# A new order of all pieces and eleven more warming matmuls in a two-layer transformer kernel

## The chip, the cores and the metric

The kernel runs on eight cores of one Trainium2 chip, all at once and without talking to each other. The time is in microseconds (us) on the device, of the slowest core. Each core has five engines that run their own instruction streams and wait for one another by semaphores: TensorE (PE in the profile; PEld is its loading of weights), VectorE (DVE), ScalarE (ACT), GpSimd (POOL) and SyncE (SP), which here only issues transfers.

## The reference

Two transformer layers act on x of 4 × 512 tokens with 256 channels and 16 heads of 16 channels, in float32. In outline:

```python
# layer 0: modulated by ada = silu(cond) @ ada_w.T + ada_b, cut into g1, g2, s1, s2, sh1, sh2
h = _ln(x) * (1.0 + s1) + sh1
q, k, v = split(h @ qkv_w.T + qkv_b);  q, k = rope(q), rope(k)
x = x + (softmax(q k / sqrt(16)) v @ proj_w.T + proj_b) * g1
h2 = _ln(x) * (1.0 + s2) + sh2
x = x + (gelu(h2 @ fc1_w.T + fc1_b) @ fc2_w.T + fc2_b) * g2
# layer 1: RMS norm, shift and scale from swiglu(cond @ w_t1 + b_t1) @ w_t2 + b_t2
h = _rmsnorm(x, g1) * (1.0 + scale1) + shift1
x = x + _mha(h)                    # the same attention with another rope
h = _rmsnorm(x, g2) * (1.0 + scale2) + shift2
x = x + _swiglu(h @ w_fc + b_fc) @ w_fo + b_fo
```

## The kernel before

Each core makes the output of one half (256 tokens) of one batch row. Layer 1 needs the keys and values of the whole row, so layer 0 is computed for both halves on each core; layer 1 has queries of the own half only, and its keys come in two halves.

Attention goes in twelve steps n of four heads: 0 to 3 are the own half in layer 0, 4 to 7 the other half, 8 to 11 layer 1. A step has these pieces. `peaks` (TensorE, line 857) makes scores only for their maxima, which `reduce` (VectorE, line 1172) takes, four to a step: 1024 wide in layer 0, and 512 wide in layer 1, where the maxima over each half of the keys are taken apart (`half_top`, then `top`). The row of maxima is put into the query tile by a small transfer, so that `scores` (TensorE, line 878) comes out with the maximum subtracted. `exp` (ScalarE, line 1525), `values` (TensorE, line 936), transposes and a division follow, and after two steps a projection (`project`, line 948). Before attention stand the norm's statistics, the transpose (`turn`, TensorE, line 796), the modulation, the projections to K and Q (`qk`, line 809) and V (line 821), the rope (`take`, `cosine`, `sine`, `rotate`, `high`, `low`) and the spreading of heads (`scatter`, TensorE, line 839, and `place`). After it comes the MLP, `up` (line 975) and `down` (line 998), with weights and activations split into a high and a low part of a reduced float format. The vectors of modulation come from matmuls `mod_0`, `net_1`, `net_2` (line 742) and `column` (line 761).

`warm` (line 735) is a matmul of a tile of zeros, `calm`, 128 × 512. Its result is read by nobody. It is there so that TensorE is not idle.

PSUM has a ring of six banks, in three pairs, for most results of TensorE; which bank a piece gets, and whose reading it must wait for, `places()` works out from the order.

What sets the order: `ORDER` is a table that gives each piece a number; every engine runs its pieces by rising number, and each piece waits on semaphores for those it needs. `USUALLY` and `ELSEWHERE` say which engine runs a piece that could run on several. `LOADS` and `load_w` are the transfers, all on SP's one queue and in its order: a load waits on SP until its target is free. The weights of the MLP come in pieces of 256 KB to two staging tiles (`stage`), so `load_w` of piece c waits for the low part (`low_w`) of piece c − 2. The weights of layer 1's projections (load `w1`, 1024 KB into `wf`) overwrite those of `net_2` and wait for it.

## Time and profile before

| what | us |
|---|---|
| three runs | 203.04, 203.01, 201.53; median 203.01 |
| profiled execution | 203.01 |
| span of its slowest core (core 5) | 201.2 |
| spans of all cores | 198.8 to 201.2 |
| TensorE, VectorE, ScalarE, GpSimd busy on core 5 | 174.9, 148.0, 104.5, 60.8 |

The profile is of one execution. A span goes from a core's first instruction to its last; the rest of the execution's time lies around it. An engine's busy time counts its arithmetic instructions, not those that issue transfers. The granted clock is the share of full speed that TensorE's matmuls had in a stretch.

### The profile page before, as it was taken

Reading aid. Unit: us, or ns where it says so; the run is one execution under the profiler, and the core shown is the slowest. Engines: PE = TensorE matmul, PEld = TensorE weight load, DVE = VectorE, ACT = ScalarE, POOL = GpSimd, SP = SyncE. Lnnn points to the kernel's source line nnn. Section 1 sums busy time; section 2 is a strip of 40 time slices with the busy share of each in tenths; the row PEclk is TensorE's granted clock in tenths of the full one; section 3 lists DMA queues with packets and bytes.
Section 4 is the critical chain, followed back from the end, with each engine's and each line's share of the span. In section 5 each row is a group of like instructions: output and inputs, shape, how many; then the busy total and the mean of one; then the engine's idle time right before and its main releaser. Section 6 shows DMA issues by size and latency. Waiting matters only on the chain.

```text
span 201.2 us, 4226 instructions; the slowest of 8 cores (198.8 to 201.2 us)
## 1 busy us (share of the span) xinstructions
PE 174.9 (87%) x1559; PEld 121.4 (60%) x1559; DVE 148.0 (74%) x297; ACT 104.5 (52%) x151; POOL 60.8 (30%) x68
## 2 busy tenths in 40 slices
PE   7688889888989999999976999968799988969993
PEld 5466644454434454887745988745455544649993
DVE  3669957899989877955477299897969998662652
ACT  2015850446957758978215567135675479052440
POOL 0410075374542301393134630225213020220500
PEclk9999997999999999999999999999969999999999
DMA  5899143502035100001026000003101303000001
GB/s 135 146 259 330 69 119 96 179 1 56 1 106 209 57 4 0 0 4 52 5 41 272 0 3 0 0 4 106 41 18 54 96 11 108 0 3 0 0 3 52
DMA packets 6628, 13.29 MB, mean 66 GB/s; under 512 B 1488, under 2 KB 2000, under 8 KB 6352
## 3 DMA queue, kind: packets, MB, share of 16 engines
q1 hardware_dynamic: 6608, 13.02, 22.1%
q8 instruction: 13, 0.21, 0.4%
q14 instruction: 7, 0.06, 0.1%
HBM read 12.70 MB, written 0.26 MB: 64 GB/s over the span
## 4 chain that ended last, share of the span: by engine, by line
PE 51%; DVE 16%; issue 15%; ACT 7%; POOL 6%; DMA 2%; DVEq 0%; ACTq 0%; POOLq 0%
PE ring L975 9%; PE ps_o L936 8%; DVE top L1172 8%; PE ps_b L998 7%; PE ring L857 6%; PE ring L839 4%; PE ring L878 4%; ACT pr L1525 4%; PE ring L809 4%; DVE half_top L1172 2%; DMA xs<-in_x 2%; PE ring L821 2%; PE ring L771 2%; POOL rstd L1697 1%; POOL wl L1752 1%
## 5 line engine op out<-in xcount | busy, mean ns | idle before, releaser
L1525 ACT ACTIVATE pr<-ring 128x1024 f32<-128x1024 f32 x48 | 47.7, 1024 | 24.0 <-PE ring L878 21.7
L1172 DVE TENSOR_REDUCE top<-ring 128x2 fp32r<-128x1024 f32 (+1 forms) x48 | 48.0, 1040 | 7.2 <-PE ring L857 6.9
L1752 POOL TENSOR_TENSOR wl<-stage,wh 128x512 fp32r<-128x512 f32 x15 | 19.7, 1319 | 51.8 <-DVE wh L1373 42.2
L857 PE MATMUL ring<-kt,qt 64*128 64x512 f32 (+1 forms) x128 | 24.2, 410 | 5.8 <-DVE half_top L1172 2.0
L936 PE MATMUL ps_o<-pr,va 128*17 128x256 f32 x384 | 27.2, 387 | 1.0 <-ACT pr L1525 0.8
L878 PE MATMUL ring<-qt,kt 64*128 64x256 f32 x192 | 21.7, 318 | 1.9 <-ACT pr L1525 0.7
L857 PEld LDWEIGHTS ring<-kt,qt 64*128 64x128 f32 x128 | 11.3, 186 | 19.7 <-issue 5.2
L878 PEld LDWEIGHTS ring<-qt,kt 64*128 64x128 f32 x192 | 14.7, 190 | 11.9 <-issue 4.4
L735 PE MATMUL ring<-calm 128*128 128x512 f32 x53 | 19.2, 477 | 2.1 <-DVE calm L1021 1.5
L809 PE MATMUL ring<-hf,wf 128*128 128x256 f32 x56 | 13.1, 383 | 2.0 <-ACT hf L1462 1.3
L975 PE MATMUL ring<-hh,wh 128*128 128x256 f32 x64 | 13.4, 291 | 1.6 <-DVE hh L1281 1.6
L936 PEld LDWEIGHTS ps_o<-pr,va 128*17 128x17 f32 x384 | 8.4, 96 | 10.4 <-issue 5.6
L1697 POOL TENSOR_TENSOR rstd<-rstd,minus_half 128x2 f32<-128x2 f32 (+1 forms) x9 | 5.8, 651 | 28.8 <-DVE rstd L1110 18.4
L735 PEld LDWEIGHTS ring<-calm 128*128 128x128 f32 x53 | 10.9, 218 | 5.2 <-DVE calm L1021 1.5
L1474 ACT ACTIVATE raw<-ring,col 128x256 f32<-128x256 f32 x14 | 5.9, 471 | 14.6 <-PE ring L809 14.6
L809 PEld LDWEIGHTS ring<-hf,wf 128*128 128x128 f32 x56 | 10.3, 190 | 4.3 <-issue 1.9
L975 PE MATMUL ring<-hh,wl 128*128 128x256 f32 x64 | 12.7, 280 | 0.0
L998 PE MATMUL ps_b<-wl,act_h 128*128 128x256 f32 x48 | 12.5, 294 | 0.0
L1172 DVE TENSOR_REDUCE half_top<-ring 128x2 fp32r<-128x512 f32 x16 | 10.5, 686 | 2.5 <-PE ring L857 2.5
L998 PE MATMUL ps_b<-wh,act_h 128*128 128x256 f32 x48 | 11.9, 281 | 0.0
L975 PEld LDWEIGHTS ring<-hh,wh 128*128 128x128 f32 x64 | 9.9, 188 | 2.7 <-DVE hh L1281 2.1
L975 PEld LDWEIGHTS ring<-hh,wl 128*128 128x128 f32 x64 | 9.8, 188 | 0.0
(141 smaller groups left out, 311.3 us busy)
## 6 DMA issues: line engine op xcount, KB each, us to landing
stage<-in_w_split SPq DMA_DIRECT2D x20, 256.0 KB, 3.3
pr<-in_w_ada SPq DMA_DIRECT2D x3, 512.0 KB, 8.6
wf<-in_w_f SPq DMA_DIRECT2D x4, 256.0 KB, 8.7
wf<-in_w_t SPq DMA_DIRECT2D x1, 1024.0 KB, 5.7
wf<-in_w_f SPq DMA_DIRECT2D x1, 1024.0 KB, 5.8
row<-in_rows SPq DMA_DIRECT2D x1, 640.0 KB, 6.0
qt<-top_t SPq DMA_DIRECT2D x40, 1.0 KB
xs<-in_x SPq DMA_DIRECT2D x2, 256.0 KB, 6.3
```

What stands on the lines that cost most here:

```text
L735: nc.tensor.matmul(place("warm", i), calm[:, 0:P], calm[:, :], start=True, stop=True).then_inc(signal["pe", "warm"], 1)
L809: last = nc.tensor.matmul(bank[:, f * TH:(f + 1) * TH], w[:, k, c:c + P], hf[:, k, tokens(h)], start=(k == 0), stop=(k == KC - 1))
L839: last = nc.tensor.matmul(to, sel[rows, part, a, first:first + P], src[rows, slot, f, :], start=(n == 0), stop=(n == 3))
L857: last = nc.tensor.matmul(found[:, e, :], qt[rows, qh, g, a, t * P:(t + 1) * P], kt[rows, g, a, keys_of(u, c)], start=True, stop=True)
L878: last = nc.tensor.matmul(pair[:, e, s * TH:(s + 1) * TH], kt[rows, g, a, t * P:(t + 1) * P], qt[rows, qh, g, a, :], start=True, stop=True)
L936: last = nc.tensor.matmul(ps_o[32 * h:32 * h + HD + 1, n % 2, :], va[:, t, QUAD * g + h, :], pr[:, 2 * pr_pair(n, tp) + h // 2, h % 2, s, ...
L975: last = nc.tensor.matmul(dst, wp[:, k, c:c + P], hp[:, k, tokens(h)], start=(first and k == 0), stop=(hp is hl and k == KC - 1), skip_gro ...
L998: last = nc.tensor.matmul(ps_b[:, t * C:(t + 1) * C], ap[:, slot, s, t * P:(t + 1) * P], wp[:, f, :], start=(f == 0 and t == 0 and wp is w2l),
L1172: nc.vector.tensor_reduce(to.rearrange("p (e c) -> p e c", e=2)[:, :, a * TT + t], found_of(n, m, c), AX_X, ALU.max, negate=True).then_inc ...
L1525: nc.scalar.activation(pr[:, 2 * pr_pair(n, tp) + a].rearrange("p e s t -> p e (s t)"), pair_of("scores", n, m)[:, :, :], ACT.Exp, scale=SCALE
L1697: nc.gpsimd.tensor_tensor(rstd[:, s], rstd[:, s], minus_half[:, 0:TT if p == BOTH else 1], ALU.pow).then_inc(signal["pool", "root"], 1)
L1752: nc.gpsimd.tensor_tensor(wl[:, chunk_at(c)], stage[c % NSTAGE][:, :], wh[:, chunk_at(c)].bitcast(F32), ALU.subtract).then_inc(signal["poo ...
```

## The change

No function changes. `NWARM` goes from 53 to 64, `LOADS` is in another order, `ELSEWHERE` has other engines for some twenty pieces, and every number of `ORDER` is new. Lines of functions move down by two.

```diff
-NWARM = 53
+NWARM = 64
...
-LOADS = ("x0", "cond", "ada0", "col", "eye", "k0", "x1", "q0", "trig0", "trig1", "proj0", "ada1", "ada2",
-         "row_v", "v0", "grow", "t1", "row", "t2", "w1")
+LOADS = ("x0", "cond", "ada0", "col", "eye", "k0", "x1", "trig0", "q0", "ada1", "v0", "trig1", "ada2", "t1",
+         "row_v", "proj0", "grow", "row", "t2", "w1")
...
-    **{("cosine", *at): "pool" for at in ((0, 0, 1), (1, 1, 0))},
+    **{("cosine", *at): "pool" for at in ((0, 0, 1),)},
...
-    **{("low_w", *at): "dve" for at in ((10,), (11,), (15,), (16,), (19,))},
-    **{("modulate", *at): "dve" for at in ((0, 0, 0, 2), (0, 1, 0, 2), (0, 1, 1, 2), (1, 0, 1, 0))},
-    **{("output", *at): "pool" for at in ((1,), (7,))},
-    **{("place", *at): "dve" for at in ((1, 0, 0, 1), (1, 1, 1, 1))},
+    **{("low_w", *at): "dve" for at in ((0,), (8,), (9,), (10,), (14,), (18,))},
+    **{("modulate", *at): "dve" for at in ((0, 0, 0, 2), (0, 1, 0, 2), (1, 0, 0, 2), (1, 0, 1, 0), (1, 1, 0, 1))},
+    **{("output", *at): "pool" for at in ((1,), (3,), (5,), (9,))},
+    **{("place", *at): "dve" for at in ((0, 0, 0, 1), (0, 1, 1, 1), (0, 0, 1, 1), (1, 1, 0, 1), (1, 0, 0, 1))},
+    **{("rescale", *at): "pool" for at in ((8,), (11,))},
...
-    ("pe", "warm"): (1, 2, 3, 4, 6, 7, 11, 13, 14, 15, 16, 21, 24, 27, 35, 38, 46, 51, 57, 67, 81, 85, 94, 128,
...
+    ("pe", "warm"): (1, 2, 3, 4, 5, 6, 7, 8, 9, 21, 31, 33, 34, 81, 99, 103, 130, 135, 153, 157, 164, 392, 393,
...
```

What the table does is seen in the instruction streams. Each row below is one kind of instruction in a row, with its line, its tiles and how many stand together.

**The opening, TensorE.** Before, from the first instruction to the second projection of K (`hf` by `wf`; `eye` by `xn` is a transpose, `calm` a warming piece):

```order
L735 MATMUL ring<-calm 128x512 x14
L742 MATMUL ring<-pr,val 32x128 x8
L761 MATMUL ring<-eye,lifted 128x4
L796 MATMUL ring<-eye,xn 128x128 x4
L735 MATMUL ring<-calm 128x512 x2
L809 MATMUL ring<-hf,wf 128x256 x8
```

Now:

```order
L737 MATMUL ring<-calm 128x512 x9
L744 MATMUL ring<-pr,val 32x128 x8
L737 MATMUL ring<-calm 128x512
L763 MATMUL ring<-eye,lifted 128x4
L798 MATMUL ring<-eye,xn 128x128 x4
L737 MATMUL ring<-calm 128x512 x3
L811 MATMUL ring<-hf,wf 128x256 x4
L798 MATMUL ring<-eye,xn 128x128 x4
```

Nine warming pieces open the program in place of fourteen, and between K and Q (four matmuls each, eight together before) now stands the transpose of the other half. The value projection of the own half and `net_1` also stand ahead of the first `peaks` now, and behind some of them before.

**Between the layers, TensorE**, from `net_2` (`wf` by `thin`) to the projections of layer 1. Before:

```order
L742 MATMUL ring<-wf,thin 32x256 x8
L761 MATMUL ring<-eye,lifted 128x4 x2
L735 MATMUL ring<-calm 128x512 x4
L796 MATMUL ring<-eye,xn 128x128 x4
L735 MATMUL ring<-calm 128x512 x3
L796 MATMUL ring<-eye,xn 128x128 x4
L975 MATMUL ring<-hh,wh 128x256 x2
...
L809 MATMUL ring<-hf,wf 128x256 x8
```

Now:

```order
L744 MATMUL ring<-wf,thin 32x256 x8
L737 MATMUL ring<-calm 128x512 x5
L763 MATMUL ring<-eye,lifted 128x4 x2
L737 MATMUL ring<-calm 128x512 x6
L798 MATMUL ring<-eye,xn 128x128 x4
L737 MATMUL ring<-calm 128x512
L798 MATMUL ring<-eye,xn 128x128 x4
L737 MATMUL ring<-calm 128x512 x2
L811 MATMUL ring<-hf,wf 128x256 x8
L977 MATMUL ring<-hh,wh 128x256 x2
```

K and Q of layer 1 stand ahead of the first `up` of the other half's MLP, and fourteen warming pieces stand where seven stood. On SP's queue three more weight pieces stand ahead of the load `w1` (`wf<-in_w_f 128x2048`) and two behind it as before; GpSimd has no `low_w` any more ahead of the roots of the new statistics, and `cosine` of K has gone from GpSimd to VectorE.

**Layer 1, VectorE**, around the residual of the second half of layer 0 (`xs<-ps_b,xs`). Before:

```order
L1172 TENSOR_REDUCE half_top<-ring 128x2 x3
L1273 TENSOR_TENSOR xs<-ps_b,xs 128x256
L1172 TENSOR_REDUCE half_top<-ring 128x2
L1202 STREAM_TRANSPOSE half_top_t<-half_top 128x32
L1103 BN_STATS stats_t<-xs 128x6
L1106 BN_AGGR mv<-stats_t 128x2
L1113 TENSOR_SCALAR rstd<-mv 128x1
L1116 TENSOR_TENSOR rstd<-rstd,mv 128x1
L1273 TENSOR_TENSOR xs<-ps_b,xs 128x256
```

Now:

```order
L1174 TENSOR_REDUCE half_top<-ring 128x2 x3
L1204 STREAM_TRANSPOSE half_top_t<-half_top 128x32
L1174 TENSOR_REDUCE half_top<-ring 128x2 x2
L1275 TENSOR_TENSOR xs<-ps_b,xs 128x256 x2
L1105 BN_STATS stats_t<-xs 128x6
L1108 BN_AGGR mv<-stats_t 128x2
L1115 TENSOR_SCALAR rstd<-mv 128x1
L1118 TENSOR_TENSOR rstd<-rstd,mv 128x1
```

Eleven maxima of layer 1 stand ahead of the residual, where seven stood, and its two parts follow each other.

Elsewhere: in layer 0 all maxima now come before the first half's residual and MLP (before, `up` and `down` stood between the scores of steps 6 and 7). Among the last sixteen maxima there are five warming pieces in a row between two `peaks`, and VectorE has lost a `low_w` and a `high_w`. In the last MLP the order was four `up`, four `down` and is now up, up, down, up, up, down, down, down; one warming piece in place of four stands ahead of its second transpose, and three in place of one behind it.

## Rows read from the trace of the kernel before

**Rows 1.** The page's first part, core 5: engine, busy us (share of span), instructions.

```profile
PE 174.9 (87%) x1559; PEld 121.4 (60%) x1559; DVE 148.0 (74%) x297; ACT 104.5 (52%) x151; POOL 60.8 (30%) x68
```

**Rows 2.** Listing of the cores: span, mean granted clock.

```profile
core 5: 201.2 us, clock 0.981
core 6: 198.8 us, clock 0.999
```

**Rows 3.** Windows of core 5: start:end, length, busy by engine, clock, DMA share, GB/s.

```profile
29.40:33.20 3.80, 3.80 (x8) 1.26 (x10) 2.67 (x6) 0.00 (x0) 1.02 (x1) 0.55 0.59 201
145.00:149.50 4.50, 4.39 (x56) 3.00 (x60) 2.47 (x4) 2.16 (x3) 0.00 (x0) 0.62 0.21 61
```

**Rows 4.** Timeline of TensorE, core 7: start, us, engine, line, operation, [idle before, releaser].

```profile
1.46 6.17 PE L735 MATMUL ring<-calm 128*128 128x512 f32 x14 [1.46 <-DVE calm L1021]
7.95 0.65 PE L742 MATMUL ring<-pr,val 128*32 128x128 f32 x16 [0.32 <-DMA pr<-in_w_ada]
```

**Rows 5.** Timeline of TensorE, core 6, opening.

```profile
10.63 1.97 PE L809 MATMUL ring<-hf,wf 128*128 128x256 f32 x8 [0.76 <-DVE hf L1389]
```

**Rows 6.** Timeline of VectorE, core 6, opening and layer 0.

```profile
14.10 0.74 DVE L1127 TENSOR_SCALAR xn<-xs,mv,rstd 128x256 f32<-128x256 f32 x2 [0.82 <-POOL rstd L1697]
...
41.04 6.87 DVE L1172 TENSOR_REDUCE top<-ring 128x2 fp32r<-128x1024 f32 x6
...
68.67 0.42 DVE L1250 TENSOR_TENSOR scaled<-lanes,rden 128x256 f32<-128x256 f32 x1
```

**Rows 7.** Windows of core 6; busy by PE, PEld, DVE, ACT, POOL.

```profile
41.00:77.20 36.20, 32.23 (x348) 16.49 (x352) 31.70 (x46) 26.26 (x29) 12.76 (x12) 1.00 0.21 60
77.20:100.10 22.90, 22.74 (x230) 17.52 (x234) 13.82 (x27) 14.73 (x20) 9.09 (x7) 1.00 0.05 13
...
146.30:161.00 14.70, 13.56 (x119) 7.62 (x120) 13.95 (x27) 8.70 (x15) 2.52 (x2) 1.00 0.19 56
```

**Rows 8.** Chain that ended last, core 6: start, us, what.

```profile
66.42 1.42 PE ps_o L936 x24
...
79.27 3.04 PE ring L975 x24
...
86.98 0.67 PE ring L878 x8
87.65 3.03 PE ps_b L998 x24
```

**Rows 9.** Timeline of TensorE, core 6, between the layers.

```profile
99.09 1.02 PE L948 MATMUL ring<-wf,hf 128*128 128x256 f32 x4
...
109.10 3.61 PE L809 MATMUL ring<-hf,wf 128*128 128x256 f32 x16
```

**Rows 10.** Timeline of GpSimd, core 6, between the layers.

```profile
97.09 0.62 POOL L1673 TENSOR_TENSOR scaled<-lanes,rden 128x256 f32<-128x256 f32 x1 [3.81 <-DVE rden L1244]
...
103.41 1.51 POOL L1697 TENSOR_TENSOR rstd<-rstd,minus_half 128x2 f32<-128x2 f32 x2
...
111.99 1.80 POOL L1657 TENSOR_TENSOR turned<-raw,trig 128x512 f32<-128x512 f32 x1
```

**Rows 11.** Timeline of VectorE, core 6, layer 1.

```profile
129.35 0.41 DVE L1273 TENSOR_TENSOR xs<-ps_b,xs 128x256 f32<-128x256 f32 x1
...
146.31 0.69 DVE L1172 TENSOR_REDUCE top<-ring 128x2 fp32r<-128x512 f32 x1 [0.54 <-PE ring L857]
```

**Rows 12.** Timeline of SP's queue, core 6: when a transfer is issued.

```profile
101.17 0.33 SPq L686 DMA_DIRECT2D wf<-in_w_f  x1
```

**Rows 13.** Transfers of core 6 by line: KB each, median us from issue to landing.

```profile
wf<-in_w_f SPq DMA_DIRECT2D x4, 256.0 KB, 8.2
...
wf<-in_w_f SPq DMA_DIRECT2D x1, 1024.0 KB, 6.2
```

**Rows 14.** Timeline of TensorE, core 6, ahead of the last MLP.

```profile
171.74 2.63 PE L735 MATMUL ring<-calm 128*128 128x512 f32 x10
```

More of the change, by code:

```diff
@@ L368 @@
-    ("any", "high_h"): (307, 409, 706),
-    ("any", "low_h"): (308, 412, 707),
-    ("pe", "up"): (318, 320, 333, 335, 413, 421, 423, 433, 709, 711, 717, 720),
-    ("act", "hidden"): (324, 328, 337, 341, 416, 431, 432, 434, 710, 712, 721, 724),
-    ("any", "high_a"): (325, 344, 350, 362, 417, 445, 450, 465, 715, 718, 726, 729),
-    ("any", "low_a"): (340, 345, 366, 367, 418, 449, 452, 466, 716, 719, 727, 731),
-    ("pe", "down"): (346, 351, 378, 379, 439, 451, 461, 467, 723, 728, 730, 732),
@@ new lines @@
+    ("dve", "widen"): (19,),
+    ("pe", "mod_0"): (20, 45),
+    ("any", "lift"): (23, 53, 91, 391),
+    ("pe", "column"): (25, 85, 107, 401),
+    ("dve", "mod_0"): (26, 98),
+    ("pe", "gates"): (118,),
+    ("dve", "gates"): (128,),
+    ("pool", "gate_bias"): (255,),
+    ("pool", "gate_proj"): (206,),
+    ("pe", "net_1"): (84,),
+    ("dve", "net_1"): (121,),
+    ("act", "net_gate"): (241,),
+    ("dve", "net_gate"): (318,),
+    ("pe", "net_2"): (388,),
+    ("dve", "net_2"): (419,),
@@ new lines @@
+    ("dve", "stats"): (13, 38, 314, 396, 400, 500, 507, 692, 693),
+    ("pool", "root"): (17, 39, 315, 397, 403, 506, 508, 694, 702),
+    ("any", "rows"): (22, 41, 316, 409, 410, 510, 511, 695, 711),
+    ("pe", "turn"): (28, 42, 317, 411, 420, 513, 514, 708, 712),
+    ("any", "modulate"): (29, 44, 332, 414, 423, 516, 522, 709, 713),
+    ("any", "bias"): (272, 334, 360, 412, 654, 735),
+    ("pe", "qk"): (40, 43, 46, 66, 424, 425, 523),
+    ("any", "take"): (47, 48, 62, 75, 426, 431, 530),
@@ new lines @@
+    ("any", "output"): (218, 289, 349, 383, 663, 682),
+    ("dve", "back"): (270, 290, 350, 384, 670, 683),
+    ("pe", "project"): (295, 296, 386, 387, 686, 689),
+    ("dve", "residual"): (301, 389, 394, 498, 499, 690, 691, 745, 746),
+    ("any", "high_h"): (333, 418, 714),
+    ("any", "low_h"): (335, 429, 715),
+    ("pe", "up"): (336, 339, 340, 357, 430, 435, 442, 447, 720, 724, 728, 731),
+    ("act", "hidden"): (337, 341, 342, 369, 436, 437, 448, 458, 721, 727, 729, 737),
+    ("any", "high_a"): (343, 344, 363, 372, 446, 459, 460, 479, 723, 733, 734, 741),
```

131 lines of the change are left out of this document (54 added, 77 removed), and 30 rows, old and new, of the table ORDER.

## The prediction

> **What bounds the kernel now.** The page comes first [rows 1]: on the slowest core TensorE is busy 174.9 us of a span of 201.2 and VectorE 148.0, so no engine is full over the whole and each stage has its own limit. The profiled execution took 203.01 us, which is also the median of the three runs (201.53 to 203.04); 1.8 us of it lie around the span. The listing by core comes second [rows 2]: core 5 is the slowest (201.2, mean clock 0.981), core 6 the fastest (198.8, clock 0.999). Core 6 has no stretch at half clock between its opening and its last matmuls, so I walk the chain on core 6 and take what the clock costs core 5 as a term of its own. In core 5's two slow stretches [rows 3] the granted clock is 0.55 and 0.62: most of each at the lower level, 1.2 GHz in place of 2.4.
>
> The windows of core 6 [rows 7] show what sets the pace. From 41 to 77 us, attention of the first layer, TensorE is busy 32.23 of 36.20 and VectorE 31.70; the maxima on VectorE (six in 6.87 us [rows 6], 1.145 each) are what the rows of scores wait for. From 77 to 100 us TensorE alone is full (22.74 of 22.90). From 100 to 146 the work is a chain through all engines, and from 146 to 161 VectorE is nearly full (13.95 of 14.70).
>
> I call E1 the end of the last projection of the first layer: 99.09 plus 1.02 [rows 9], so 100.1 on core 6. The sum goes by stages.
>
> **(a) The clock, −1.2 us.** Core 5 is 2.4 us behind core 6 [rows 2], with two stretches [rows 3]. The change has eleven more warming matmuls: the chain between the layers gets fourteen in place of seven, layer-1 attention ten in place of four, and the second stretch (145 to 149 us) lies there; the first (29 to 33) lies among the first maxima, where seven stand in place of two. I do not expect all eight cores to be spared, so the slowest is taken to keep one of two: half of 2.4. Bounds: −2.4 (all spared) to +1.2 (a third one).
>
> **(b) Head, 0.** Fourteen warming matmuls open the program; nine will. On core 6 the first projection (K) starts at 10.63 us [rows 5], and the transpose for the other half waits for xn, ready at 14.84 [rows 6]. The changed order puts that transpose ahead of Q, and a value projection (1.97, as long as the row for K, with as many matmuls), a modulation product (0.65 [rows 4]) and net_1 (as many matmuls) ahead of the first maxima. They come some 1.4 us later by this, but the same 3.3 us of TensorE work stood between the first maxima before, so the ninth maximum (41.04 [rows 6]) comes when it did. Bounds: −1.2 (the moved work fits into the wait for xn) to +2.0 (Q, one unit of 1.97, now starts behind that wait and nothing makes it up).
>
> **(c) Layer-0 attention and its first MLP, +1.0.** The changed order does all maxima of the layer before the first half's residual and MLP. From 41.0 on VectorE has 24 maxima of 1.145 (27.5) and, as I estimate from its order, 6.4 of small pieces: 33.9 if packed. TensorE then still has four up pieces (two in 3.04), four down (two in 3.03), twelve value pieces (three in 1.42), eleven score pieces (two in 0.67) [rows 8], four projections of 0.8 to 1.0 [rows 9] and a transpose of half a microsecond: 25.2. Packed, E1 is 41.0 + 33.9 + 25.2 = 100.1, no change. With the share of idle time that VectorE has now in 41 to 77 us (4.5 of 36.2 [rows 7]) the 33.9 are 38.7, and E1 is 104.9, +4.8. I take +1.0, nearer the packed end, because TensorE's whole work in the two stages is 32.23 + 22.74 = 55.0, of which 29.8 are left for the first, against the 32.23 with which VectorE shares it today. Lower bound −1.0, from the estimate of the small pieces.
>
> The change also sends the outputs of steps 3, 5 and 9 and two rescalings to GpSimd. A piece of that size took 0.62 there [rows 10] and 0.42 on VectorE [rows 6]; I cost it at nothing, because VectorE sets the pace here and the value pieces of the next step cover the 0.20. The Trainium skill speaks against such a move ("GPSIMD Engine Reference", Engine selection: elementwise work on a tile belongs on VectorE, where GpSimd is about half as fast with two inputs). By that rule alone, with VectorE's time counted as free, the five moves cost 5 × 0.20 = 1.0, and the sum would stand 1.0 higher.
>
> **(d) Between the layers, +0.4 at the second half's residual.** Now the reciprocal root on GpSimd starts at 103.41 [rows 10], right behind a weight split that holds GpSimd; the change has no split there. K of layer 1 starts at 109.10 [rows 9], E1 + 9.0, behind an up piece; in the new order K and Q stand ahead of all ups. K then waits for its weights, whose load waits for net_2 on SP's queue: issued at 101.17 [rows 12], landing 6.2 later [rows 13], so E1 + 7.3 at the latest, −1.7 to −1.9. The cosine product of K moves from GpSimd (1.80 [rows 10]) to VectorE, which takes well under half of that: −0.5. But eleven instead of seven maxima now come before the second half's residual, + 4 × 0.69 = 2.8 (the windows' 146 to 161 us have sixteen of these half-size maxima and little else). Sum +0.4, with four more maxima done. Bounds: −0.6 (the four fit into waits) to +2.4 (the load lands two later).
>
> **(e) From that residual to the first maximum over the other half's keys, −1.8.** It is 129.35 to 146.31 now, 17.0 [rows 11]. Nine maxima stand in it and five will, −2.8 of VectorE's time, and both residuals and statistics stand back to back. What is left is the chain's own pieces through ScalarE, TensorE and VectorE, which I add up to about 15.2. Bounds: −2.5 to 0 (that chain already sets the 17.0).
>
> **(f) The last sixteen maxima, −1.0.** The stretch is 14.70 [rows 7]; VectorE loses a weight split and a cast in it, about 1.0 together. Five warming matmuls stand between two groups of scores there; ten took 2.63 [rows 14], so at worst 1.3 is added. Bounds −2.1 to +0.3.
>
> **(g) The end, −0.2.** The last transpose waits behind one warming piece in place of four (−0.4, part of it hidden); one down piece now stands between the ups and may stall on its gate, +0.2. Bounds −0.6 to +0.6.
>
> **Sum:** −1.2 + 0 + 1.0 + 0.4 − 1.8 − 1.0 − 0.2 = −2.8 from 203.0: **200.2 us**. One per cent, 2.0 us, is about what a measurement of this kernel can tell from no change.
>
> **Rivals.** *R1, denser: 198.0.* No core loses clock (another −1.2), and VectorE packs fully in (c) (another −1.0). For it: the added warming stands where the rows show the fall. Against it: VectorE idles 12% of the stretch from 41 to 77 us today, with the same three pairs of banks between it and TensorE. Chance 0.2.
>
> *R2, the weights land late: 202.2.* K's load has no slack any more. The 256 KB loads of the head took 8.2 [rows 13]; if this one does, K is 2.0 later and the gain of (d) is gone. For: in the new order a further three weight pieces are loaded ahead of it on the same queue. Against: they are requested before net_2 starts, and would mostly have landed. Chance 0.18.
>
> *R3, slower: 206.1.* The opening becomes too short for the clock. On core 7 the fourteen warming matmuls took 6.17 us, 0.44 each, where ten late in the program took 2.63; the sixteen matmuls behind them are fast at once (0.65) [rows 4, 14]. So the rise came when they were nearly through. Nine end at 1.46 + 9 × 0.44 = 5.4 us, with 2 us of nothing before the modulation product. If the projections then start at 1.2 GHz, the first is hidden behind the wait for xn, but the other three are not: 3 × 1.97 = +5.9. It decides from the point where 4.8 us of TensorE's work runs at the lower level, two and a half projections. Against it: with three warming pieces behind the first transpose TensorE is nearly always busy from 8 us on. That TensorE's default state is the throttled one and that activity releases it stands in the Trainium skill ("TensorE: Matmul & The Clock Gate", Part 1); core 7's opening agrees. Chance 0.12.
>
> My forecast has 0.5; its own range is 198.6 to 202.0. That the change does not do what it says is no rival, as the instruction orders show it.
>
> **Range and chances.** From below R1, 197.2, to 203.8, where (c) comes at nearly its upper bound; that holds R2 and leaves out R3. Faster by over 1% (under 201.0): 0.7 of the forecast's 0.5 and nearly all of R1, 0.55. Slower by over 1%: R3, 0.12. Within 1%: 0.33.
>
> **What would show it.** (a) at most one stretch under full clock on the slowest core after 20 us; (b) the ninth maximum at 40 to 42 us; (c) E1 at 100 to 102; (d) K of layer 1 at E1 + 7.2, released by its load; (e) 15.2 from residual to maximum; (f) 13.7 for the sixteen maxima. I am wrong if E1 passes 104, if the projections before 20 us take 3.7 each, or if the stages (d) to (f) together gain less than a microsecond.

## The result, and the profile after

The changed kernel took 213.83 us (median of four runs, 212.83 to 216.2) against 203.02 for the kernel before beside it: a ratio of 1.051, 95% interval 1.047 to 1.056. It is five per cent slower; the forecast was 200.2 and the range ended at 203.8. (Ratios here and below compare only executions that were not lengthened by a lower granted clock on some cores, which leaves two of the seven of e13_back, whose seven go from 207.87 to 216.88, and four of the seven of e14_back_warm; in the experiments told as batch 3 the kernel before itself took 211.2, so that no ratio from there is used.)

The page of the profiled execution (214.33 us) begins, for its slowest core, core 1:

```profile
span 212.5 us, 4255 instructions; the slowest of 8 cores (206.1 to 212.5 us)
...
PE 187.6 (88%) x1570; PEld 129.8 (61%) x1570; DVE 150.1 (71%) x299; ACT 101.5 (48%) x145; POOL 61.6 (29%) x72
```

TensorE, with eleven matmuls more than in [rows 1], is 12.7 us longer busy. VectorE is 2.1 us longer busy, with two instructions more: the line to keep in mind, as not all of this busy time will turn out to be work. The listing of the cores (span, mean granted clock) answers [rows 2]:

```profile
core 1: 212.5 us, clock 0.938
...
core 5: 207.1 us, clock 0.965
core 6: 208.5 us, clock 0.959
core 7: 206.1 us, clock 0.975
```

Every core is slower than every core before, and core 6, once free of half clock, has a mean of 0.959. By the stages of the prediction core 6 stands as follows; the last column is a mended kernel of the last batch, e15_load_again, told below. All are read from timelines: the start of the ninth maximum, the end of the last layer-0 projection (E1), the start of K of layer 1, the first residual of the second half, the first maximum over the other half's keys (`top`), the end of the last maximum, the start of the last MLP's first `up`, the end of its last `down`.

| core 6 | before | forecast | after | e15 |
|---|---|---|---|---|
| ninth maximum starts | 41.04 | 41.0 | 41.46 | 41.32 |
| E1 | 100.1 | 101.1 | 101.4 | 99.5 |
| E1 to K of layer 1 | 9.0 | 7.2 | 9.2 | 6.9 |
| E1 to the residual | 29.2 | 29.6 | 33.1 | 29.3 |
| residual to first `top` | 17.0 | 15.2 | 15.3 | 15.3 |
| sixteen maxima, first start to last end | 14.6 | 13.7 | 17.3 | 14.0 |
| last projection's end to `up` | 6.0 | not priced apart | 7.2 | 6.2 |
| `up` to the last `down`'s end | 17.3 | not priced apart | 19.8 | 17.3 |

So the loss lies at three places: between the layers, among the last sixteen maxima, and in the last MLP. On other cores there is a fourth, the first MLP: E1 is 104.7 on core 1.

**What happens there.** Between the layers, VectorE of core 6 (timeline; start, us, engine, line, operation, names, shapes, count, [idle before, releaser]):

```profile
105.87 1.87 DVE L1132 TENSOR_SCALAR xn<-xs,rstd 128x256 f32<-128x256 f32 x2 [0.26 <-POOL rstd L1699]
...
107.92 0.20 DVE L1088 SCALAR_TENSOR_TENSOR mod<-small,col 128x2 f32<-128x2 f32 x1
108.04 0.15 DVE L1086 COPY mod<-small 128x2 f32<-128x2 f32 x1
108.11 1.25 DVE L1088 SCALAR_TENSOR_TENSOR mod<-small,col 128x2 f32<-128x2 f32 x1
```

The same instruction, with 128 × 2 elements, takes 0.20 us and, started 0.19 us later, 1.25. GpSimd of core 6 in the same stretch:

```profile
105.03 0.80 POOL L1699 TENSOR_TENSOR rstd<-rstd,minus_half 128x2 f32<-128x2 f32 x1 [0.80 <-DVE rstd L1118]
105.80 1.26 POOL L1709 TENSOR_TENSOR xs<-xs,row 128x512 f32<-128x512 f32 x1
...
108.07 1.27 POOL L1754 TENSOR_TENSOR wl<-stage,wh 128x512 fp32r<-128x512 f32 x1
```

The long `mod` starts 0.04 us after GpSimd's weight split (`low_w`, L1754) and ends at 109.36; the split ends at 109.34. The two `xn` start 0.07 after the sum with the bias (`bias`, L1709) and last as long as its 1.26 plus 0.6. **VectorE is held until GpSimd's piece is over**, and the profile counts the time that it is held as busy: no idle time and no releaser stand there. TensorE of core 6 is the one that shows the wait:

```profile
107.79 0.66 PE L798 MATMUL ring<-eye,xn 128*128 128x128 f32 x4 [1.23 <-DVE xn L1132]
108.20 0.71 PE L737 MATMUL ring<-calm 128*128 128x512 f32 x2
110.60 5.38 PE L811 MATMUL ring<-hf,wf 128*128 128x256 f32 x16 [1.68 <-DVE hf L1391]
```

It idles 1.23 and 1.68 us, and then runs K and Q in 5.38 where [rows 9] has 3.61: the granted clock has fallen. The windows of core 6 (length, busy by PE, PEld, DVE, ACT, POOL, then the clock) put numbers on it; the second answers the third of [rows 7]:

```profile
110.60:115.70 5.10, 5.10 (x17) 4.21 (x17) 1.41 (x3) 0.00 (x0) 0.00 (x0) 0.67 0.13 43
149.80:167.20 17.40, 16.12 (x108) 9.77 (x105) 12.31 (x24) 7.19 (x12) 4.55 (x4) 0.80 0.11 31
```

The first MLP shows the same on core 7: `xn` on VectorE, GpSimd's two pieces, and TensorE's transpose:

```profile
79.36 2.62 DVE L1129 TENSOR_SCALAR xn<-xs,mv,rstd 128x256 f32<-128x256 f32 x2 [0.81 <-POOL rstd L1699]
...
79.29 1.27 POOL L1709 TENSOR_TENSOR xs<-xs,row 128x512 f32<-128x512 f32 x1
80.53 1.31 POOL L1754 TENSOR_TENSOR wl<-stage,wh 128x512 fp32r<-128x512 f32 x1
...
82.13 0.63 PE L798 MATMUL ring<-eye,xn 128*128 128x128 f32 x4 [1.93 <-DVE xn L1129]
```

Two `xn` in 2.62 us where the pair in [rows 6] took 0.74: one is held by each of GpSimd's pieces. And the last MLP of core 6, with the weight split `low_w.19` behind the roots and `act_l` near the end:

```profile
182.15 1.34 DVE L1132 TENSOR_SCALAR xn<-xs,rstd 128x256 f32<-128x256 f32 x1 [0.44 <-POOL rstd L1699]
...
199.91 1.78 DVE L1310 TENSOR_TENSOR xs<-xs,row 128x512 f32<-128x512 f32 x1
...
182.09 1.26 POOL L1754 TENSOR_TENSOR wl<-stage,wh 128x512 fp32r<-128x512 f32 x1
...
199.74 1.40 POOL L1741 TENSOR_TENSOR act_l<-sines,act_h 128x512 fp32r<-128x512 f32 x1 [5.84 <-DVE act_h L1301]
...
183.55 0.44 PE L798 MATMUL ring<-eye,xn 128*128 128x128 f32 x2 [1.55 <-DVE xn L1132]
...
186.12 0.63 PE L977 MATMUL ring<-hh,wh 128*128 128x256 f32 x2
```

TensorE waits 1.55 us, and soon after a pair of `up` matmuls takes 0.63, where at full clock a pair takes 0.40 (same core, from 116.05 us on). Over all eight cores the durations are of two kinds with nothing between: `xn` (L1129) 48 times 0.40 to 0.42 and 16 times 1.35 to 1.36; `mod` eight times 0.20 and eight times 1.25. So these are not rare disturbances but part of the order.

What is not held: VectorE's maxima, whose source is PSUM. Four and five of them, while GpSimd works through whole pieces beside them:

```profile
126.57 2.49 DVE L1174 TENSOR_REDUCE half_top<-ring 128x2 fp32r<-128x512 f32 x4 [0.35 <-PE ring L859]
149.86 3.08 DVE L1174 TENSOR_REDUCE top<-ring 128x2 fp32r<-128x512 f32 x5 [2.46 <-PE ring L859]
...
127.01 1.28 POOL L1741 TENSOR_TENSOR act_l<-val,act_h 128x512 fp32r<-128x512 f32 x1 [2.10 <-ACT act_h L1603]
...
151.06 1.27 POOL L1754 TENSOR_TENSOR wl<-stage,wh 128x512 fp32r<-128x512 f32 x1 [11.86 <-ACT wh L1587]
```

0.62 us each, no more than in [rows 11]. The Trainium skill states this as a rule ("SBUF — State Buffer", Who interferes with whom): VectorE and GpSimd share a pair of ports to SBUF that the first to start holds for its whole instruction, and the other waits. By the same section an instruction of VectorE with two inputs in SBUF contends with a GpSimd piece that reads SBUF, one in a mode that uses both pairs of ports contends with GpSimd too, and a reduction never does. The trace agrees: 0.20 against 1.25 for `mod`, which has two inputs in SBUF, 0.41 against 1.35 for `xn`, which has one (that it runs in such a mode no row shows), and the maxima unchanged.

Which pieces are held can be counted, over all cores of ten of the traces (before, after, e1 to e4, e7, e13, e15, e16), from those of VectorE that started inside a GpSimd piece over 128 × 512. Every one with two inputs in SBUF was held (`xs<-xs,row` 24 times, 1.78 for 0.68), and so was every `xn` (128 times) and every cast within SBUF (65 times). None that reads PSUM was: a sum with one input in PSUM and one in SBUF (`held<-ps_o,held`) took 0.42 all 48 times, a cast out of PSUM (`qt<-ring`) 1.22 all 25 times, both as with GpSimd idle. Nor was a transpose within SBUF (`lanes<-held`, 56 times 0.44). The other way round GpSimd is held: in the kernel before, on all eight cores, its `act_l` starts 0.03 us behind a sum of VectorE and takes 1.75 in place of 1.28. On core 6, VectorE, then GpSimd:

```profile
85.56 0.64 DVE L1308 TENSOR_TENSOR xs<-xs,row 128x512 f32<-128x512 f32 x1
...
85.59 1.75 POOL L1739 TENSOR_TENSOR act_l<-val,act_h 128x512 fp32r<-128x512 f32 x1 [0.36 <-DVE act_h L1299]
```

Why the old order had none of it at these places: there, two of these sums (`bias` after the MLPs' inputs) ran on VectorE, and behind the reciprocal roots (L1697) at these places GpSimd had pieces that had to wait for what VectorE makes from its `xn`. The change put `bias` or a weight split right behind the root. The root releases VectorE's `xn` and GpSimd's next piece at the same moment, and by the rows above GpSimd starts 0.06 to 0.07 us earlier. Elsewhere the old order had held pieces too; the part on why the prediction was wrong comes back to them.

### The profile page after: what moved, and what is told of

Read it like the earlier page. It is cut to its first block and busy times, and to the rows that moved or that the text cites. A ratio compares the mean times of both kernels' runs of the same rounds, so it can differ in the third digit from the quotient of the medians.

```text
span 212.5 us, 4255 instructions; the slowest of 8 cores (206.1 to 212.5 us)
## 1 busy us (share of the span) xinstructions
PE 187.6 (88%) x1570; PEld 129.8 (61%) x1570; DVE 150.1 (71%) x299; ACT 101.5 (48%) x145; POOL 61.6 (29%) x72
## 5 line engine op out<-in xcount | busy, mean ns | idle before, releaser
L859 PE MATMUL ring<-kt,qt 64*128 64x512 f32 (+1 forms) x128 | 25.5, 421 | 4.1 <-ACT qt L1508 0.7
L1754 POOL TENSOR_TENSOR wl<-stage,wh 128x512 fp32r<-128x512 f32 x14 | 17.9, 1276 | 33.8 <-ACT wh L1587 20.8
L737 PE MATMUL ring<-calm 128*128 128x512 f32 x64 | 25.2, 499 | 2.6 <-DVE calm L1023 1.5
L880 PEld LDWEIGHTS ring<-qt,kt 64*128 64x128 f32 x192 | 14.9, 194 | 11.2 <-DVE top L1174 4.5
L737 PEld LDWEIGHTS ring<-calm 128*128 128x128 f32 x64 | 13.5, 225 | 8.3 <-issue 2.0
L811 PE MATMUL ring<-hf,wf 128*128 128x256 f32 x56 | 15.5, 430 | 2.2 <-DVE hf L1391 1.7
L977 PE MATMUL ring<-hh,wh 128*128 128x256 f32 x64 | 14.7, 315 | 0.8 <-DVE hf L1391 0.8
L977 PE MATMUL ring<-hh,wl 128*128 128x256 f32 x64 | 14.0, 304 | 0.0
L1587 ACT ACTIVATE wh<-stage 128x512 fp32r<-128x512 f32 x14 | 8.8, 628 | 8.2 <-DMA stage<-in_w_split 8.2
L1000 PE MATMUL ps_b<-wl,act_h 128*128 128x256 f32 x48 | 12.6, 296 | 0.0
L977 PEld LDWEIGHTS ring<-hh,wh 128*128 128x128 f32 x64 | 11.1, 211 | 1.7 <-issue 1.4
L798 PE MATMUL ring<-eye,xn 128*128 128x128 f32 x28 | 5.8, 327 | 6.3 <-DVE xn L1132 2.8
```

What stands on the lines that cost most here:

```text
L737: nc.tensor.matmul(place("warm", i), calm[:, 0:P], calm[:, :], start=True, stop=True).then_inc(signal["pe", "warm"], 1)
L811: last = nc.tensor.matmul(bank[:, f * TH:(f + 1) * TH], w[:, k, c:c + P], hf[:, k, tokens(h)], start=(k == 0), stop=(k == KC - 1))
L859: last = nc.tensor.matmul(found[:, e, :], qt[rows, qh, g, a, t * P:(t + 1) * P], kt[rows, g, a, keys_of(u, c)], start=True, stop=True)
L880: last = nc.tensor.matmul(pair[:, e, s * TH:(s + 1) * TH], kt[rows, g, a, t * P:(t + 1) * P], qt[rows, qh, g, a, :], start=True, stop=True)
L977: last = nc.tensor.matmul(dst, wp[:, k, c:c + P], hp[:, k, tokens(h)], start=(first and k == 0), stop=(hp is hl and k == KC - 1), skip_gro ...
L1000: last = nc.tensor.matmul(ps_b[:, t * C:(t + 1) * C], ap[:, slot, s, t * P:(t + 1) * P], wp[:, f, :], start=(f == 0 and t == 0 and wp is w2l),
```

## Experiments

The theory: pieces of GpSimd placed behind the roots hold VectorE's next pieces on the path, and TensorE, idle meanwhile, comes back at half clock. Rivals: the shorter opening, the weights' load, and the new order as such.

**Undoing the collisions, place by place (batch 1).** No engine choice changes; GpSimd's order does, and with it the place of one weight piece on ScalarE and of one sum on VectorE.

```
e1_first_mlp  GpSimd  -low_w.6, root, bias, low_w.7, low_a
                      +low_w.6, bias, root, low_a, low_w.7
e2_between    GpSimd  -root, bias, pick, low_w.11, low, low, low_a
                      +root, low_w.11 (later, by its high part), low, pick; bias behind low_a
e3_last_mlp   GpSimd  -root, root, low_w.19, low_a
                      +low_w.19, root, root; bias (on VectorE) behind low_h
e4_all        the three together
```

> The changed kernel, with two GpSimd pieces of the first half's MLP moved: the bias product of the other half goes ahead of the root of the statistics, and low_w.7 behind the first low_a, so that neither runs while VectorE makes the normalised rows. Theory P (an elementwise product on GpSimd holds VectorE's SBUF products until it ends, and TensorE, idle meanwhile, loses its clock): the rows take 0.7 in place of 2.6 us, the stretch at half clock around 80 to 87 us goes on most cores, and the time is 1.9 to 3.6 below the changed kernel's 213.8, 210.2 to 211.9. Rival W (the clock falls for want of warming pieces there, whatever VectorE does): the wait of TensorE stays about as long, time within 0.8 of 213.8.

> The changed kernel, with GpSimd's bias product of the second MLP moved behind its first low_a, pick behind the low part of K, and the cast of weight piece 11 on ScalarE behind the cast of the activations, so that GpSimd is idle while VectorE makes the rows and the modulation between the layers. Theory P: rows 0.7 in place of 1.9 and the last modulation piece 0.2 in place of 1.25; the projection of layer 1 comes 7.0 after E1 in place of 9.15, the stretch at half clock at 110 us goes; 2.2 to 4.0 below 213.8, 209.8 to 211.6. Rival L (the load of the projection's weights, not VectorE, ends that wait): the projection stays at E1 + 8.5 or later, time within 1.0 of 213.8.

> The changed kernel, with low_w.19 on GpSimd put ahead of the roots of the last statistics instead of behind them, and the last bias product on VectorE put ahead of the MLP's activations. Theory P: the rows 0.35 in place of 1.35, the wait of TensorE for the second transpose 0.5 in place of 1.55, the half clock in the first two up pieces goes on most cores; 1.0 to 3.0 below 213.8, 210.8 to 212.8. Rival O (the new order of up and down is what costs the end): the time from the first up to the end stays 18.3 or more, time within 1.0 of 213.8.

> The moves of the three kernels before together. Theory P: they add up, 5 to 9 below 213.8, 204.8 to 208.8; what stays above 203 is the opening's half clock and the order of the last MLP. Rival W: the clock falls in other places instead and less than half of the separate gains adds up, above 210.

Measured, beside 202.82 for the kernel before: 207.98 (ratio 1.023, 1.017 to 1.029), 210.43 (1.029, 1.021 to 1.038), 210.82 (1.036, 1.028 to 1.043), and 203.65 for all three (1.0055, 1.0009 to 1.0102). Each place is worth microseconds, the three together 10.2 of the 10.8 that the change had lost, more than the 5 to 9 expected; singly they sum to 12.3, as the first gave 5.9 for at most 3.6 expected. In the traces each edit mends its own place on all eight cores and leaves the other two as they were: from the 25th maximum to the first `up` 18.0 us in e1 (19.8 to 21.9 in the changed kernel), K at E1 + 6.9 in e2 (9.1 to 9.2), 6.2 from the last projection to `up` in e3 (7.2). The stretch at half clock right behind the place is gone with it on all cores. On core 1 of the changed kernel the stretch from the 25th maximum to the first `up` is 21.9 us and from there to E1 19.0; in e1 they are 18.0 and 17.2. That is 5.7, of which about 0.8 is not this place's: from 97 to 104 us core 1 has a granted clock of 0.81, and core 2, with the same but no half clock there, takes 18.0 from `up` to E1 as well.

**Putting a collision into the kernel before (batch 2).** `bias` of the second half goes to GpSimd, right behind the roots of layer 1, and the `xn` behind these (`rows`, L1130) goes from ScalarE to VectorE, both as the change has them.

```
e8_inject  = the kernel before  VectorE  -bias  +rows
                                GpSimd   root, root, +bias, low_h
                                ScalarE  -rows
```

> The kernel before, with one collision put in: the bias product of the second MLP goes from VectorE to GpSimd, right behind the roots between the layers, and the rows of layer 1 go from ScalarE to VectorE, as the changed kernel has them. Theory P: these rows take 1.9 in place of 0.7, TensorE waits 1.2 longer between the layers and more cores lose clock there; 0.8 to 3.0 above the kernel before (202.8), 203.6 to 205.8. Rival L (K waits for its weights or its place behind an up piece anyway): hidden, within 0.6 of it.

Measured: 204.41 (1.010, 1.004 to 1.016), +1.5 us. On core 0, VectorE, GpSimd, then TensorE:

```profile
104.79 1.70 DVE L1130 TENSOR_SCALAR xn<-xs,rstd 128x256 f32<-128x256 f32 x2
...
104.80 1.28 POOL L1707 TENSOR_TENSOR xs<-xs,row 128x512 f32<-128x512 f32 x1
...
106.64 1.08 PE L796 MATMUL ring<-eye,xn 128*128 128x128 f32 x4 [0.50 <-DVE xn L1130]
```

The first of the two `xn` is held (1.44 of the 1.70 us); by the records it starts 0.01 us ahead of GpSimd's piece, so at that distance they do not tell who is first. The transpose then takes 1.08 where 0.66 is usual, and K starts at E1 + 10.5 to 11.2, where before it was 9.0 to 9.6 on seven cores. `rows` moved to VectorE without the sum behind the roots was not run. Two moved pieces make, in the old order, the effect that most of the loss of the new one consists of.

**The wait or the clock? (batch 3 and 4).** In e9_warm the collisions stay and twenty warming pieces fill the waits.

```
e9_warm  TensorE  +6 warm ahead of the first MLP's transpose, +5 ahead of K of layer 1,
                  +4 and +5 ahead of two more transposes
```

> The changed kernel with no piece of any other engine moved, and twenty more warming matmuls in the waits in which its clock falls: six ahead of the transpose of the first MLP, four and five around the last transpose between the layers, five ahead of the last transpose of all. Rival W (the clock is all of the loss): it comes near the fourth kernel, 203.5 to 206. Theory P (VectorE held by GpSimd makes the waits, and the clock's fall is a second price behind them): the rows still take 2.6, 1.9 and 1.35, the waits of 1.9, 1.2, 1.05 and 1.0 us stay, only the clock's part comes back: 2.5 to 5.5 below 213.8, 208.3 to 211.3.

It took 213.55, but in batch 3, so the time expected is not tested. On its core 7 the mean clock is 1.0 and `xn` of the first MLP is still 2.66: the wait stays without any fall of the clock, which thus follows from it and doesn't cause it. The price was divided in batch 4, on the mended kernel e16_spread_again (below): e13_back puts the collisions back there, e14_back_warm adds the twenty warming pieces.

```
e13_back       = e16_spread_again - the edits of e1, e2, e3
e14_back_warm  = e13_back + the twenty warming pieces of e9_warm
```

> The kernel with the six single warming pieces, and the five GpSimd pieces back where the change had put them, in front of VectorE's. This prices the collisions whole on a kernel whose other faults are mended. Collision theory: +8 to +10 over the kernel without them, thus 207 to 210; xn pieces of 1.2 to 1.4 us each on VectorE, half clock behind them. Rival (the ten us taken back earlier came half from the other faults, which the same edits happened to hide): +3 to +5, 203 to 205.

> The kernel with the collisions back, and twenty warming pieces in the waits that they cause (six and four ahead of transposes, five ahead of K of layer 1, five ahead of the second transpose of the last MLP). This divides the price: what is left over the kernel without collisions is the wait itself plus the warming pieces' overhang. If half the price is the clock: +4 to +6 over the kernel without collisions, clock at 0.99 or more on most cores. If nearly all is the wait: +7 to +9, no better than without the warming pieces. If nearly all is the clock: +1 to +3.

Measured, beside 203.03 before: 200.8 without collisions (ratio 0.990, 0.985 to 0.995), a ratio of 1.030 with them (1.022 to 1.039), and 1.011 with them and the warming pieces (1.006 to 1.017). By the ratios: the collisions cost 0.0406 × 203.0 = 8.2 us here, of which the warming pieces give back 3.8. The stages say where, in each kernel on the cores named:

| stage | e16 | e14: wait alone | e13: with half clock |
|---|---|---|---|
| 25th maximum to first `up` | 17.94 (core 0) | 19.84 (core 0) | 21.41 (core 1) |
| E1 to K | 6.93 (core 0) | 9.69 (core 0) | 9.16 (core 1) |
| K to layer 1's first `peaks` | 13.95 (core 0) | 13.88 (core 0) | 15.61 (core 1) |
| last projection to `up` | 6.16 (core 0) | 7.08 (core 0) | 7.16 (core 5) |
| `up` to the end of `down` | 17.28 (core 0) | 17.75 (core 0) | 20.33 (core 5) |

The waits are 1.9 + 2.2 + 0.9 + 0.5 = 5.5 us (taking e13's 9.16 for the second; the warming pieces overhang by 0.5 there), on every core. The clock adds 1.6 and 1.7 in the first two on one core, 2.6 in the last on another; no core of e13 has all of them. So of the 8.5 us by which e13's slowest core (206.1) is behind e16's (197.6) about two thirds is VectorE held, and the rest the clock that falls behind it. In the changed kernel as it came the clock's share is larger: its core 1 has half clock at five places between 20 and 200 us.

**What the rest of the new order is worth.** With the collisions gone e4_all stood at 203.65, not at 200.2. Three places were left: the head, where on core 0 TensorE idles 2.81 us before the transpose of the other half and Q runs at half clock behind it; the sixteen maxima, 15.0 to 18.1 us with half clock on seven cores; the last MLP, 18.0 from `up` to the end on cores at full clock.

```
e5_head      = e4_all, TensorE: +5 warm in the opening (14 again); transpose of the other half behind Q
e6_keys      = e4_all, TensorE: v.1.1 moved behind row.8, -5 warm among the sixteen maxima
                       VectorE: the reading of v.1.1 earlier too
e7_three     = e4_all + both + the last MLP's old order (four up, four down)
e10_open     = e4_all, TensorE: +5 warm in the opening
e11_load     = e7_three, SP: load q0 back ahead of trig0
e12_spread   = e11_load, TensorE: +6 single warm between the sixteen maxima
```

> The fourth kernel (all the moves against collisions, 203.65) with the opening back at fourteen warming matmuls and the transpose of the other half behind the first Q instead of ahead of it. Theory S (nine are too few: TensorE idles until the modulation product, the clock falls at 8 to 9 us and again in the wait for the other half, and this costs the slowest core 2 to 4 us by the ninth maximum): no stretch at half clock between 8 and 25 us, the ninth maximum at 39.7 to 41.2 on all cores in place of 39.7 to 43.6, and 1.5 to 3.5 less, 200.2 to 202.2. Rival N (the wait for the other half hides the slow start): the ninth maximum moves by less than 0.6 on most cores, time within 0.8 of 203.65.

> The fourth kernel with the last value projection (v.1.1) moved up to right behind row.8 and the five warming matmuls between two peaks of step 9 taken out. Theory F (TensorE's other work is used up before the last sixteen maxima, the five warming pieces stand ahead of peaks that VectorE waits for, the clock falls some 10 us into the stretch and the value projection then runs at half): sixteen maxima in 14.0 to 14.8 in place of 14.8 to 18.1, no half clock from 145 to 162 us on most cores, 1.0 to 3.0 less, 200.7 to 202.7. Rival V (VectorE's own work sets the stretch): the stretch keeps within 0.5 of its length on cores without half clock and the time is within 0.8 of 203.65, or the clock falls all the more without the five pieces and it is slower.

> The fourth kernel with the changes of the two before and the last MLP in the old order (four up, then four down). If the three are independent: 3.0 to 6.5 below 203.65, 197.2 to 200.7, which beats both kernels; the last MLP takes 17.3 in place of 18.0. Rival W (the clock falls somewhere else for each stretch that is cured): above 201.5.

e6 gave 201.9 (0.9976, 0.9937 to 1.0016): −1.75, the sixteen maxima down to 14.0 to 15.8. e5 gave nothing, 204.01 (1.002, 0.9985 to 1.0059), against what was expected: Q now stood ahead of the transpose, and on core 0 TensorE idled 3.4 us before it. What that was came out in e7. e7 gave 201.26 (0.9937, 0.9898 to 0.9976), short of the 197.2 to 200.7 expected. Its cores 0, 4 and 7 start Q at 14.3 to 15.4 where the others do at 12.3 to 13.2. The load `q0` of Q's weights, which the change had put behind `trig0`, was the one that came late, and it was moved back. (The slowest core of that trace is another one, core 3: it is at half clock from 40 to 54 us and takes 37.2 for the 24 maxima in place of 34.0. Why is not known, and what the load alone is worth is not separated from it.)

> The fourth kernel (all moves against collisions, 203.65) with five more warming matmuls at the opening, fourteen as before the change, and nothing else. Theory S (nine are too few): half clock at 8 to 12 us goes on every core, 0.5 to 1.5 less, 202.2 to 203.2. Rival Q (what sets the head now is the load of Q's weights, which the change put behind the first table of the rope, and the wait for the other half, so the opening is hidden): within 0.5 of 203.65, and the third projection starts when it did (15.6 to 19.6).

> The seventh kernel (201.26) with the load of Q's weights put back ahead of the first table of the rope, as before the change. Theory Q (in the seventh kernel three cores of eight waited for that load, Q starting at 14.3 to 15.4 in place of 12.3 to 13.2, and the clock fell there): Q at 12.3 to 13.3 on all cores, the ninth maximum at 40 to 41 on all, 1.0 to 2.5 less, 198.8 to 200.3. Rival K (K's weights or the other half's rows then come later on the same queue): within 0.6 of 201.26.

> The kernel of the last expectation with six single warming matmuls spread between the peaks of steps 9 to 11 over the second half's keys. Theory F (TensorE has too little other work among the last sixteen maxima and the clock falls at 150 to 157 us, so that the scores and values behind run at half): no half clock from 145 to 163 us on six cores or more, the stretch from the last maximum to the last exponential 6.6 in place of 7.4, 0.5 to 1.5 below that kernel. Rival B (each warming piece takes a bank that peaks need): sixteen maxima longer than 15.0, no gain.

These fell into batch 3, so that their ratios (0.977, 0.951, 0.955) settle nothing. The trace of e10 does settle something (granted clocks 0.975 to 0.991): with fourteen opening pieces, and nothing else changed, the eight matmuls of K take 1.96 to 1.97 on all eight cores, where in e4_all, with nine, they take 2.4 to 3.8 on six. Nine are too few for the clock, then; but the ninth maximum does not come earlier (39.7 to 44.7, for 39.7 to 43.6), as on three cores Q runs at half clock behind a wait instead. Of e11 the two shortest executions, 200.07 and 201.36, and Q at 12.6 to 13.8 on every core, gave reason to run it and e12 again in batch 4:

> The changed kernel with the bias products and weight splits moved off the five waits, the fourteen opening warming pieces, the value projection of layer 1 earlier, the last MLP in its old order, and the load of q0 back ahead of trig0. It ran once already, beside a kernel before that was itself disturbed (211 us); its undisturbed executions took 200.1 and 201.4. Collision theory, with all else mended: 199.5 to 201.5, ratio to the kernel before 0.985 to 0.993, ahead of the kernel before by what the prediction gave the new order. Rival (the new order itself is no better than the old): 202.5 to 204, ratio about 1.00.

> The same with six single warming pieces among the last sixteen maxima, where half clock stood on most cores. If half clock there prices the slowest core: 198.5 to 200.5, ratio 0.98 to 0.988, no half clock from 130 to 162 us on seven or eight cores. Rival (a warming piece costs as much as it gives back, since VectorE sets the pace there): within 0.5 of the kernel without them.

e15_load_again: 200.18 (0.986, 0.982 to 0.990). It is the best kernel seen, 1.4% ahead of the one before and 6% ahead of the changed one. e16_spread_again: 200.79 (0.990, 0.985 to 0.995), 0.6 us behind it and not clearly apart: the six warming pieces keep the clock at 1.0 on seven cores and cost as much as they give, as its rival said (the sixteen maxima take 14.8 on every core, for 14.0 to 15.8 in e15). The page of e15, slowest core:

```profile
PE 177.1 (90%) x1570; PEld 123.2 (62%) x1570; DVE 144.4 (73%) x299; ACT 101.2 (51%) x145; POOL 61.8 (31%) x72
```

The same 299 instructions of VectorE as in the changed kernel take 144.4 us in place of 150.1. The 5.7 us between them were waiting, counted as work. VectorE and TensorE of its core 6, at the place shown above:

```profile
103.88 0.62 DVE L1132 TENSOR_SCALAR xn<-xs,rstd 128x256 f32<-128x256 f32 x2 [0.26 <-POOL rstd L1699]
...
104.68 0.15 DVE L1088 SCALAR_TENSOR_TENSOR mod<-small,col 128x2 f32<-128x2 f32 x1
...
106.39 3.69 PE L811 MATMUL ring<-hf,wf 128*128 128x256 f32 x16 [0.72 <-DVE hf L1391]
```

## Why the prediction was wrong

The step that failed is in (c), (d) and (g): what a piece on GpSimd does to VectorE was put at nothing, without a reason. (c) prices five moved pieces by their own length, and these are not the ones that hold; the ones that do, two sums, three weight splits and one `act_l`, it does not name. (d) even read that a weight split on GpSimd delayed a root [rows 10], and counted its absence as clear ground; what the change put behind the root instead was not looked at as something that could hold VectorE. The rule that was weighed, that such a piece is slower on GpSimd by some 0.2 us, measured the wrong thing: the price was not on GpSimd but 0.9 to 1.2 us of VectorE beside it, for each piece caught, and with the clock that fell behind the waits 8.2 us in all (e13).

- **(a) The clock, −1.2: wrong in sign.** At most one stretch at half clock was forecast for the slowest core; it has five between 20 and 200 us, and one at 0.81. The warming pieces had been counted where TensorE idled before; half clock came behind the new waits.
- **(b) Head, 0: +0.4 on core 6** and on the mean of the cores; core by core, −1.7 to +2.4 (39.98 to 42.70, for 40.31 to 43.00 before). The rival R3 saw the place and the mechanism, not the size. On core 2 the opening's last warming pieces and the 2.42 us behind them look like this:

```profile
1.46 4.21 PE L737 MATMUL ring<-calm 128*128 128x512 f32 x9 [1.46 <-DVE calm L1023]
8.09 1.08 PE L744 MATMUL ring<-pr,val 128*32 128x128 f32 x16 [2.42 <-DMA pr<-in_w_ada]
...
12.29 2.69 PE L811 MATMUL ring<-hf,wf 128*128 128x256 f32 x8
15.29 0.63 PE L798 MATMUL ring<-eye,xn 128*128 128x128 f32 x4 [0.31 <-issue]
15.77 1.89 PE L811 MATMUL ring<-hf,wf 128*128 128x256 f32 x8
```

  The modulation product, 0.65 in [rows 4], takes 1.08 and K 2.69 for 1.97 [rows 5]; Q, at 1.89, is fast. R3 wanted two and a half projections at half clock, and one was, in part, on four of the eight cores. That nine opening pieces are the reason is what e10 shows.
- **(c) +1.0: +0.9 on core 6** from the ninth maximum on, so near by chance, and E1 2.2 to 4.5 later than before on the cores with half clock at 80 to 87 us. The packing itself was better than forecast: the 24 maxima took 33.95 us where 33.9 was worked out, and without collisions E1 comes at 99.5, 1.6 before the forecast. On core 6 a gain of 0.9 (58.1 from the ninth maximum to E1 in e15, 59.1 before) and a loss of 1.8 make the +0.9.
- **(d) +0.4: +3.9.** K came at E1 + 9.2 for 7.2, of which the two held pieces are 2.2; the half clock behind them is another 1.6 (15.6 for 14.0 from K to the first `peaks`). K was expected to wait for its load (issued at 102.50); it waited for `hf`. Without collisions it is E1 + 6.9 and the residual E1 + 29.3, for 7.2 and 29.6.
- **(e) −1.8: right** on six cores, 15.3 for 15.2, and on core 6 it stays 15.3 in e15; cores 0 and 1, with half clock from 139 and 142 us on, take 16.9. VectorE there, in the changed kernel:

```profile
134.58 0.76 DVE L1275 TENSOR_TENSOR xs<-ps_b,xs 128x256 f32<-128x256 f32 x2 [0.17 <-PE ps_b L1000]
...
149.86 1.29 DVE L1174 TENSOR_REDUCE top<-ring 128x2 fp32r<-128x512 f32 x2 [2.46 <-PE ring L859]
```

- **(f) −1.0: wrong**, 17.3 on core 6 and 15.0 on cores 2, 5 and 7. Half clock there priced 2.3; the five warming pieces in a row and a late `v.1.1` cost too (e6, which does not separate the two). With both mended it is 14.0 on a core at full clock, −0.6.
- **(g) −0.2: wrong**, +3.7 on core 6 (1.2 to `up` and 2.5 behind it). `low_w.19` holds the `xn` before the last transpose, `act_l` holds the last sum; the down piece between the ups, priced at +0.2, costs 0.7 (18.0 in e4 and 17.3 in e15, which has the old order, both on cores at full clock).

With the collisions out of the way and the head, the keys and the last MLP repaired, the order takes the 200.2 of the sum. This doesn't save the forecast, since those repairs are not in the change, and that the number agrees is luck in part: (c) comes to −0.9 there for +1.0, (f) to −0.6 for −1.0. Nor had any rival the mechanism: R1 kept to the clock and VectorE's packing, R2 to loads, R3 to the opening.

And the trace of the kernel before did show it, off the path. VectorE of its core 6, beside `low` on GpSimd:

```profile
115.78 1.78 DVE L1140 TENSOR_TENSOR turned<-raw,trig 128x512 f32<-128x512 f32 x1
...
115.40 1.61 POOL L1725 TENSOR_TENSOR low<-turned,high 128x512 fp32r<-128x512 f32 x1 [1.61 <-ACT high L1483]
```

In the changed kernel the same product (L1142 there) takes 0.68 at 115.77 us, with GpSimd idle. Nor was it the only one. Adding up, for each core, by how much VectorE's pieces exceed the shortest of the same form (where that is over 0.3 us) gives an estimate of 5.1 to 6.5 us of holding in the kernel before, 7.4 to 8.3 in the changed one and 1.4 to 1.8 in e15. VectorE's own work is thus much the same in all three, 141.5 to 143.1 us, and the change did not so much add holding as put it on the path: the four pieces of the kernel before that lose most on core 6, 0.8 to 1.1 us each, stand nowhere in that core's chain that ended last. Such rows, set side by side with GpSimd's, would have given the price of a collision before the change was weighed: 1.1 us each, at five places of the path, and a rival at an estimated 200.2 + 5.5 = 205.7 before any loss of clock.

## What to carry to other kernels

Price a piece that is moved to GpSimd, or moved along its queue, by what VectorE does during its 1.3 us, not by its own length: ask for each root, each release, which instruction of VectorE and which of GpSimd become ready at the same moment, and put GpSimd's piece ahead of the release or behind what follows. In these traces that concerns VectorE's pieces with two inputs in SBUF, its `xn` and its casts within SBUF, and none that reads PSUM; and it costs only where the held piece is on the path. In a profile, look for one form of instruction with two durations; being held is counted as busy, so neither the list of waits nor the idle column shows it. And where a chain has a wait taken out or put in, add the clock: in these kernels a wait of 1.2 to 1.9 us of TensorE was followed, on five or six of the eight cores (e13), by half clock that cost 0.9 to 2.6 us more.

## What the runs showed of the hardware

- A VectorE instruction over 128 × 2 numbers took 1.25 us in place of 0.20 when a GpSimd piece of 128 × 512 had started 0.04 us earlier, and ended 0.02 us behind it; the second of two `xn` could be held by the next GpSimd piece in its turn. Maxima out of PSUM were not held.
- GpSimd is held in its turn when VectorE starts first: `act_l` took 1.75 in place of 1.28 where a sum of VectorE had started 0.03 us earlier, on all eight cores of the kernel before. `low`, with 1.61 us for 1.28, also started beside a sum of VectorE that ran already (115.17 to 115.85 us on core 6).
- VectorE's pieces that read PSUM, and transposes within SBUF, took the same time beside a GpSimd piece as without one (0.42, 1.22 and 0.44 in the rows counted above).
- Besides 1.0 and about 0.5 there is a granted clock of 0.81. In the changed kernel cores 0 to 3 had it together around 100 us, and cores 2 and 3 alone from 20 to 26; this window is core 1's:

```profile
97.50:104.30 6.80, 6.80 (x60) 5.47 (x52) 3.37 (x8) 0.87 (x2) 1.27 (x1) 0.81 0.27 80
```

  In batch 3 it stayed for tens of microseconds, as on core 2 of e9_warm:

```profile
118.00:160.00 42.00, 39.20 (x343) 28.19 (x342) 30.24 (x62) 23.38 (x35) 13.02 (x12) 0.81 0.08 21
```

  In e11 it was cores 0 to 3, in e9 cores 2 to 5, in e12 cores 2 and 3 alone. What brings it was not tried. The Trainium skill ("TensorE: Matmul & The Clock Gate", Seeing it yourself) tells of such a level, 13/16, as a limit on current that takes a whole die of four cores; e11 agrees; cores 2 and 3 alone, in e12 and at 20 us of the changed kernel, and cores 2 to 5 of both dies in e9 do not, and there the measurement stands.
- Warming pieces that fill a wait keep the clock (e14, seven cores at 0.99 or more), but didn't pay for themselves among the sixteen maxima, where VectorE sets the pace (e16 against e15).
